# Second self-attention of a decoder: its memory products in 32-row tiles, its score products in 64-row tiles

### What does this kernel compute?

```python
def step(carry, qkv):
    M, z = carry                      # 32x32 and 32 for each head
    q, k, v = qkv                     # 64 tokens
    sq = _sigma(q)                    # elu + 1
    denom_q = jnp.sum(sq * z[:, :, None, :], axis=-1, keepdims=True) + EPS
    A_mem = jnp.matmul(sq, M) / denom_q
    scores = jnp.matmul(q, jnp.swapaxes(k, -2, -1)) * inv_sqrt_dk
    scores = jnp.where(causal, -jnp.inf, scores)
    A_dot = jnp.matmul(jax.nn.softmax(scores, axis=-1), v)
    A_s = beta * A_mem + (1.0 - beta) * A_dot
    sk = _sigma(k)
    denom_k = jnp.sum(sk * z[:, :, None, :], axis=-1, keepdims=True) + EPS
    V_prev = jnp.matmul(sk, M) / denom_k
    M_new = M + jnp.einsum('bhtk,bhtv->bhkv', sk, v - V_prev)
    z_new = z + jnp.sum(sk, axis=-2)
    return ((M_new, z_new), A_s)
```

### Which lines change?

The memory loses its zeros (`memory` is 32 x 33 per head, heads `g` above each other in the partitions). It is read with one 32-row product per head instead of one 128-row product per chunk, each row group `g` writing a bank of its own (`psR`); segment 1 uses the banks 2 to 5, segment 0 the banks 4 to 7. The update of the memory is one VectorE operation instead of four. The spread keys hold two heads, not four, and a score product is 64 rows high. `psP` and `psB` move to the banks 6 and 7, which `psR` shares; new waits guard this. The score maximum becomes a stage of its own, the key spreading too, and the lists of stages are put in another order.

```diff
-        self.memory = ph.sb("memory", [P, DC, HC * (DK + 1)])
+        self.memory = ph.sb("memory", [P, DC, DK + 1])
-        self.kdiag_flat = store[:, 4 * F:6 * F]
-        self.kdiag = self.kdiag_flat.rearrange("p (b c s g t) -> p b c s g t", b=2, c=DC, s=2, g=HC)
+        self.kdiag_flat = store[:, 4 * F:5 * F]
+        self.kdiag = self.kdiag_flat.rearrange("p (b c s g t) -> p b c s g t", b=2, c=DC, s=2, g=2)
...
-        psT, psA, psB, psP = ps[:, 0], ps[:, 1], ps[:, 2], ps[:, 5]
-        psS = ps[:, 3:5].rearrange("p b n -> p (b n)")
-        psM = (ps[:, 6:8].rearrange("p b (c n) -> p (b c) n", c=2)[:, :, 0:HC * (DK + 1)]
-               .rearrange("p c (g n) -> p c g n", g=HC))
+        psT, psA, psP, psB = ps[:, 0], ps[:, 1], ps[:, 6], ps[:, 7]
+        psS = ps[:, 2:4].rearrange("p b n -> p (b n)")
+        psR = [ps[:, first:first + HC, 0:DC * (DK + 1)].rearrange("p g (c n) -> p g c n", c=DC) for first in (4, 2)]
+        psU = ps[:, 4, 0:DC * (DK + 1)].rearrange("p (c n) -> p c n", c=DC)
...
 # VectorE, remember
-                    for g in range(HC):
-                        r = slice(g * DK, (g + 1) * DK)
-                        block = memory[r].rearrange("p c (g n) -> p c g n", g=HC)[:, :, g]
-                        nc.vector.tensor_tensor(block, psM[r, :, g], block, ALU.add).then_inc(m_ready, 1)
+                    nc.vector.tensor_tensor(memory[:], psU, memory[:], ALU.add).then_inc(m_ready, 1)
...
-            run_stages(dve, [(4, shift), (3, read_memory(0)), (5, low_a), (4, sums), (3, remember(0)), (2, sigma_q),
-                             (1, low_xn), (0, statistics), (4, combine), (3, read_memory(1)), (2, sigma_k),
+            run_stages(dve, [(4, tops), (3, read_memory(0)), (4, shift), (5, low_a), (3, remember(0)), (2, sigma_q),
+                             (4, sums), (1, low_xn), (0, statistics), (2, sigma_k), (3, read_memory(1)), (4, combine),
                              (5, residual), (3, remember(1)), (1, once(context_weights)),
...
-            run_stages(act, [(3, keep_sk), (5, high_a), (4, exponentials), (2, keep_q), (4, keep_pT), (1, high_xn),
-                             (2, keep_k), (2, keep_v), (0, normalise), (3, once(high_context)), (5, each(high_w2)),
+            run_stages(act, [(3, keep_sk), (5, high_a), (2, keep_q), (4, exponentials), (2, keep_k), (1, high_xn),
+                             (4, keep_pT), (2, spread_k), (2, keep_v), (0, normalise), (3, once(high_context)), (5, each(high_w2)),
...
 # TensorE, read_memory(s)
                     if s == 0:
-                        freed(pe, m_ready, t, 2 * HC, 2 * HC, back=1)
+                        freed(pe, m_ready, t, 2, 2, back=1)
+                        freed(pe, mixed_ready, t)
+                        freed(pe, x_added, t, back=3)
+                        reached(pe, k_read, t, HC, HC)
                     else:
-                        reached(pe, m_ready, t, HC, 2 * HC)
+                        reached(pe, m_ready, t, 1, 2)
+                        freed(pe, pT_ready, t, 2, 2, back=1)
                     for c in range(DC):
-                        mm = nc.tensor.matmul(psM[:, c].rearrange("p g n -> p (g n)"),
-                                              skq[:, p, c, 2 * s:2 * s + 2], memory[:, c], start=True, stop=True)
+                        for g in range(HC):
+                            r = slice(g * DK, (g + 1) * DK)
+                            mm = nc.tensor.matmul(psR[s][:, g, c], skq[r, p, c, 2 * s:2 * s + 2], memory[r, c],
+                                                  start=True, stop=True)
...
 # TensorE, local_scores
                 for c in range(DC):
-                    for s in range(2):
-                        mm = nc.tensor.matmul(psS[rows[s], c * HC * SEG:(c + 1) * HC * SEG], qT[:, p, c, rows[s]],
-                                              kdiag[:, p, c, s], start=False, stop=c % 2 == 1)
+                    for half, r in enumerate(rows):
+                        for s in range(2):
+                            mm = nc.tensor.matmul(psS[rows[s], (half * DC + c) * P:(half * DC + c + 1) * P],
+                                                  qT[r, p, c, rows[s]], kdiag[r, p, c, s], start=False, stop=c == DC - 1)
...
-            run_stages(pe, [(3, turn_sk), (3, read_memory(0)), (5, turn_a), (2, queries), (4, turn_probs), (3, sum_update(0)),
-                            (1, turn_xn), (2, keys), (4, attend), (3, read_memory(1)), (2, values),
+            run_stages(pe, [(3, turn_sk), (3, read_memory(0)), (5, turn_a), (2, queries), (3, sum_update(0)), (2, keys),
+                            (1, turn_xn), (4, turn_probs), (2, values), (3, read_memory(1)), (4, attend),
                             (5, out_projection), (3, sum_update(1)), (3, local_scores)])
```

More of the change, by code:

```diff
@@ L1239, in heads, with by_group @@
             return ap.rearrange("t (n k) -> t n k", k=DK)
-        def by_chunk(ap):
-            return ap.rearrange("t (c n k) -> t c n k", c=DC, k=DK)
+        def by_group(ap):
+            return ap.rearrange("t (c g k) -> t g c k", c=DC, k=DK)
         def for_each(ap):
-            return ap.rearrange("t (c n) -> t c n", c=DC).unsqueeze(3).to_broadcast([SEG, DC, HC, DK])
+            return ap.rearrange("t (g c) -> t g c", c=DC).unsqueeze(3).to_broadcast([SEG, HC, DC, DK])
         def once(stage):
@@ L1383, in stage @@
                     reached(dve, readout, t, s + 1, 2)
-                    flat_den = den[:, s].rearrange("p (c n) -> p c n", c=DC)
-                    nc.vector.tensor_scalar(flat_den, psM[:, :, :, DK], 1e-6, None, ALU.add).then_inc(den_ready, 1)
+                    flat_den = den[:, s].rearrange("p (g c) -> p g c", c=DC)
+                    nc.vector.tensor_scalar(flat_den, psR[s][:, :, :, DK], 1e-6, None, ALU.add).then_inc(den_ready, 1)
                     reached(dve, den_ready, t, s + 1, 2)
@@ L1388, in stage @@
                     reached(dve, rden_ready, t, s + 1, 2)
-                    nc.vector.tensor_tensor(by_chunk(v_prev[here]), psM[k_rows, :, :, 0:DK], for_each(rden[k_rows, s]),
+                    nc.vector.tensor_tensor(by_group(v_prev[here]), psR[s][k_rows, :, :, 0:DK], for_each(rden[k_rows, s]),
                                             ALU.mult).then_inc(vprev_ready, 1)
@@ L1396, in stage @@
                                             ALU.subtract).then_inc(vd_ready, 1)
-                    nc.vector.tensor_tensor(rden_b[q_rows, s], rden[q_rows, s], beta[q_rows], ALU.mult).then_inc(beta_ready, 1)
+                    nc.vector.tensor_tensor(rden_b[q_rows, s].rearrange("t (g c) -> t g c", c=DC),
+                                            rden[q_rows, s].rearrange("t (g c) -> t g c", c=DC),
+                                            beta[q_rows].rearrange("t (c g) -> t g c", c=DC), ALU.mult).then_inc(beta_ready, 1)
                     reached(dve, beta_ready, t, s + 1, 2)
                     freed(dve, a_ready, t)
-                    nc.vector.tensor_tensor(by_chunk(from_memory[here, p]), psM[q_rows, :, :, 0:DK],
+                    nc.vector.tensor_tensor(by_group(from_memory[here, p]), psR[s][q_rows, :, :, 0:DK],
                                             for_each(rden_b[q_rows, s]), ALU.mult).then_inc(fm_ready, 1)
@@ L1407, in stage, with tops, shift @@
                     reached(dve, u_psum, t, s + 1, 2)
-                    for g in range(HC):
-                        r = slice(g * DK, (g + 1) * DK)
-                        block = memory[r].rearrange("p c (g n) -> p c g n", g=HC)[:, :, g]
-                        nc.vector.tensor_tensor(block, psM[r, :, g], block, ALU.add).then_inc(m_ready, 1)
-                return stage
-            def shift(t, p):
+                    nc.vector.tensor_tensor(memory[:], psU, memory[:], ALU.add).then_inc(m_ready, 1)
+                return stage
+            masked = psS.rearrange("t (n k) -> t n k", n=H)
+            def tops(t, p):
                 reached(dve, scores, t)
                 freed(dve, shifted, t)
-                masked = psS.rearrange("t (n k) -> t n k", n=H)
                 nc.vector.tensor_reduce(top[:, p], masked, AX_X, ALU.max).then_inc(top_ready, 1)
+            def shift(t, p):
                 reached(dve, top_ready, t)
@@ L1432, in sums @@
                 reached(dve, inv_ready, t)
-                nc.vector.tensor_tensor(inv_r[:, p], inv[:, p], rest[:], ALU.mult).then_inc(invr_ready, 1)
+                by_chunk = "p (c r n) -> p c r n"
+                nc.vector.tensor_tensor(inv_r[:, p].rearrange(by_chunk, c=DC, n=2),
+                                        inv[:, p].rearrange("p (r c n) -> p c r n", c=DC, n=2),
+                                        rest[:].rearrange(by_chunk, c=DC, n=2), ALU.mult).then_inc(invr_ready, 1)
             def combine(t, p):
@@ L1516, in keep_k, with spread_k @@
                 nc.scalar.activation(relu[:, 1], view, ACT.Relu).then_inc(k_relu, 1)
+            def spread_k(t, p):
                 freed(act, scores, t)
```

(13 more changed lines are left out.)

### What did one profiled run look like?

One profiled execution on the slowest core, in us unless ns is written; L12 is line 12 of the kernel. 1 busy time (PEld: TensorE's weight loads), 2 busy tenths in 40 slices (PEclk: granted clock), 3 DMA queues, 4 the chain that ended last, 5 costly groups with the idle time before them and its releaser, 6 DMA issues. The chain is left out here.

```text
span 1139.5 us, 24541 instructions; the slowest of 8 cores (1133.5 to 1139.5 us)
## 1 busy us (share of the span) xinstructions
PE 1004.7 (88%) x9466; PEld 665.0 (58%) x9466; DVE 781.1 (69%) x1569; ACT 648.2 (57%) x1422; POOL 367.2 (32%) x635
## 2 busy tenths in 40 slices
PE   4999977899989859888779999999998688889997
PEld 2454425676666424444457868686876365457885
DVE  4436325589999636899638888899988645475653
ACT  3334237776666548989856656666554144227763
POOL 2433422022344126798611031212121245242000
PEclk9999997999999979999989999999999968989999
DMA  8402600000000050000020000100000061003651
GB/s 272 141 1 83 212 1 1 1 2 1 2 1 2 1 194 1 1 1 1 1 81 2 2 2 3 39 2 2 2 2 2 3 208 38 1 2 119 196 156 48
DMA packets 13452, 52.20 MB, mean 46 GB/s; under 512 B 2635, under 2 KB 2891, under 8 KB 10008
## 3 DMA queue, kind: packets, MB, share of 16 engines
q1 hardware_dynamic: 12904, 47.49, 12.8%
q10 hardware_dynamic: 432, 3.15, 0.9%
HBM read 49.58 MB, written 1.05 MB: 44 GB/s over the span
## 5 line engine op out<-in xcount | busy, mean ns | idle before, releaser
L643 ACT ACTIVATE x_probs<-x_banks,x_ntop 128x77 f32<-128x77 f32 x256 | 79.2, 335 | 22.5 <-DVE x_ntop L525 22.5
L1297 POOL TENSOR_TENSOR a_rs<-a_mv,all_eps 128x1 f32<-128x1 f32 x16 | 3.0, 190 | 204.0 <-DVE a_mv L1346 204.0
L1102 PE MATMUL f_banks<-store_first,f_qxT 128*128 128x512 bf16 x128 | 41.6, 409 | 21.9 <-ACT f_qxT L1038 21.9
L1112 PE MATMUL f_banks<-store_store,f_qhT 128*128 128x512 bf16 x256 | 57.9, 379 | 2.3 <-DVE all_x L1023 1.5
L2084 DVE TENSOR_TENSOR store_store<-store_store 128x1024 bf16<-128x1024 f32 x30 | 37.2, 1241 | 28.0 <-ACT store_store L2134 27.9
L643 ACT ACTIVATION_READ_ACCUMULATOR x_probs<-x_banks,x_ntop 128x1 f32 x256 | 55.1, 215 | 0.0
L987 DVE SCALAR_TENSOR_TENSOR f_hid<-f_banks,store_scale,f_b 128x512 f32<-128x512 f32 x64 | 45.3, 745 | 13.4 <-DMA f_b<-in_b_f 8.9
L1638 PE MATMUL a_banks<-a_xh,store_wh 128*128 128x128 bf16 x512 | 50.4, 222 | 3.2 <-ACT a_v L1531 1.8
L2389 PE MATMUL l_banks<-all_x,store_store 128*128 128x256 bf16 x384 | 48.4, 277 | 4.2 <-DVE all_x L2112 3.2
L1638 PE MATMUL a_banks<-a_xl,store_wh 128*128 128x128 bf16 x512 | 50.5, 222 | 0.0
L1638 PE MATMUL a_banks<-a_xh,store_wl 128*128 128x128 bf16 x512 | 50.2, 221 | 0.0
(11 more groups left out here) (380 smaller groups left out, 3027.5 us busy)
## 6 DMA issues: line engine op xcount, KB each, us to landing
store_store<-in_w_f SPq DMA_DIRECT2D x32, 512.0 KB, 4.6
store_store<-in_w_f SPq DMA_DIRECT2D x8, 1024.0 KB, 15.0
all_x<-in_x SPq DMA_DIRECT2D x16, 256.0 KB, 3.2
store_store<-in_w_x SPq DMA_DIRECT2D x4, 1024.0 KB, 9.4
store_store<-in_w_a ACTq DMA_DIRECT2D x3, 1024.0 KB, 11.0
store_store<-in_w_x0q SPq DMA_DIRECT2D x1, 1024.0 KB, 8.1
store_store<-in_w_x0k SPq DMA_DIRECT2D x1, 1024.0 KB, 10.8
store_store<-in_w_x0v SPq DMA_DIRECT2D x1, 1024.0 KB, 13.0
```

What stands on the lines that cost most here:

```text
L643: e = nc.scalar.activation(probs[:, p, h], psS(j)[:, n], ACT.Exp, bias=ntop[:, p, h:h + 1], accum_out=total[:, p, h:h + 1])
L1102: mm = nc.tensor.matmul(psH(n), qxT[:, p, c, :], ffn.up(c)[:, n * D:(n + 1) * D], start=c == 0, stop=c == DC - 1)
L1112: mm = nc.tensor.matmul(psY, qhT[:, p, c, :], ffn.down(c), start=c == 0, stop=c == FC - 1)
```

### How fast was the old version?

| | before |
|---|---|
| time, median of 3 runs | 1141.67 us (1141.2 to 1142.63) |
| the profiled execution's own time / its span | 1141.28 / 1139.5 us |
| spans of the eight cores | 1133.5 to 1139.5 us |
| TensorE busy, whole span | 1004.7 us (88%) |
| VectorE / ScalarE / GpSimd busy | 781.1 / 648.2 / 367.2 us (69% / 57% / 32%) |

### What was predicted before the run?

TensorE was taken to bound the second attention. Savings of 0.85 (scores) and 0.9 (reads) less 0.2 (waits) made 1.55 us a round, 25 us in sixteen: 1141.7 to 1117, shaded to 1116 us, between 1104 and 1136.

### What happened to the run time?

Run time stayed within half a per cent, up by 0.43%.

The kernel after takes 1146.75 us, median of 5 runs (1145.93 to 1149.05), against 1141.67 us before (1141.2 to 1143.29 in 5 runs beside it). The ratio is 1.0043, 95% interval 1.0029 to 1.0058: slower by 0.4%, where 2.2% faster was forecast. The profiled execution took 1146.52 us, its span on the slowest core, core 2, is 1144.7 us.

A forecast was written before the change was run, and what follows sets the result against it.

The forecast's parts named there:

- a read of 32 passes of 33 columns takes 0.6 us, near the 0.46 us of the update: Memory reads on TensorE: 0.6 us each instead of 1.07 us, saving 0.45 us, twice a round.
- The strongest other way: Memory reads: weight loads go one after the other, 0.85 us more a round, 1155 us; slower by over 0.2% had chance 0.15.
- the new orders cost 0.2 us of waits a round: Stage orders of the second attention: tighter waits, charged at 0.2 us a round against the savings.
- a bonus: Pipeline ends: shorter chains fill and drain the pipeline faster, so the forecast was shaded from 1117 to 1116 us.
- The clock: TensorE in the second attention: taken as busy at the full granted clock, with no term for a lower one.
- The score products: Score products on TensorE: 32 passes of 128 columns in four quadrants, 1.88 to about 1.0 us, saving 0.85 us a round.
- VectorE's update: Memory update on VectorE: four operations of 290 ns to about one, twice a round, nearly 1.8 us less.

### Why was the prediction wrong?

The main cause of the measured outcome is that two parts of the change, each of little weight alone, are costly together. One is the memory part: the memory without zeros, its reads in 32-row products, the banks and waits that go with them, and the single update operation. The other is the new order of the stages. With the short score products and the new order, but the old memory, the kernel took 1133.5 us, ratio 0.9914 to before. With the short score products and the memory part, but the old order, it took 1133.4 us, ratio 0.9913. With everything it took 1146.75 us, ratio 1.0043. Either one alone leaves the gain that the score products bring, 0.9%; both turn it into a loss of 0.4%. I foresaw neither half of the reason: the new reads are not shorter, so the memory part had nothing to give, and with the new order it keeps TensorE at half the clock for about 15 of the first 60 us.

The second attention has sixteen rounds. Call the first three the start, the next twelve the middle and the rest the end; as means of the eight cores these took 53.1, 231.3 and 30.5 us before and 60.3, 226.1 and 34.5 us after. My sum gave the middle 18.6 us, and 5.2 were gained. It gave the start and the end 6.2 us together, and 11.1 were lost.

**The step that failed in every round: "a read of 32 passes of 33 columns takes 0.6 us, near the 0.46 us of the update".** It took 1.03 us, as long as the read of eight passes that it replaced (0.91 to 1.01 us from start to start). I took the floor from a product with 32 weight columns and added little for 128, and I set it against 1.07 us, the length of a row that overlaps the next product. Run with 64 weight columns instead of 128, in a kernel that leaves the query half of the read out, the same 32 passes took 0.59 us. Dropping the zero blocks cut the streamed columns from 132 to 33, but the weights that are loaded are the 128 token columns either way, and they are loaded four times as often, in four row groups. One load of 32 rows by 128 columns takes 187 ns (median), one of 128 rows by 128 columns in the kernel before 190 ns. This fits the Trainium skill, "TensorE: Matmul & The Clock Gate", section "LDWEIGHTS (loading the stationary operand)": "A 32×128 weight load takes the same time as a 128×128 weight load"; the trace agrees, with 187 against 190 ns. The term was 0.9 us a round, 14 us in all, and came to nothing; in the middle, where the clock was full, the kernel with the memory part is even 4.0 us longer than the one without (226.1 against 222.1).

**The strongest other way, in which row groups load one after the other (1.8 us a read), was wrong too.** It was sized by a projection's 56 ns a pass, which are bf16 products. Going from 64 to 128 columns adds 54 ns to one fp32 load (133 to 187 ns), so 128 columns cost about 108 ns by this estimate, and 32 such loads in a row some 3.4 us. They took 1.03 us: the four groups load side by side. The other side came all the same, by a path that I had not priced.

**The second step that failed: "the new orders cost 0.2 us of waits a round".** The cost was not in the round but at the ends. In the middle the new order alone saved 1.7 us. But in the first rounds, before the first out products are in flight, nothing covers VectorE's chain between the second read and the second update: TensorE waited 3.0 and 1.9 us, where before it waited 0.4 and 0.6. With the order alone the kernel took 1146.5 us, ratio 1.0032, and its start grew from 53.1 to 57.1 us. My sum multiplied one round by sixteen and even gave the ends a bonus.

**The clock was put at nothing.** Behind or at the end of a wait of 3.0 us the kernel after ran at a granted clock of 0.5, or 1.2 GHz, for about 10 us on four cores and about 7 on the others. With the order alone, or with the order and the short scores, the same wait was there (2.96 us) and the clock was low for only some 3.4 us of the whole start. Count as lost clock the length of a stretch times the missing clock: at the start the whole change lost 7.7 us, without its memory part 1.7, and the two starts differ by 5.5 us (60.3 and 54.8). With the old order and the memory part the start took 52.8 us and lost 1.7. So at the start the waits of the order and the memory part are needed together. At the end the whole change lost 8.5 us and without the memory part 3.4, but the short scores alone lost 6.6 there, with neither; there the cause is less clear.

What the clock costs shows within one program. With the value products put behind the second read for the first three tiles, the kernel took 1141.6 us, ratio 0.9993, and all its cores waited 2.46 us at the same place. Two kept the full clock and had a start of 53.0 us, four lost 3.4 us of clock and took 56.1, two lost 6.8 and took 58.9.

The Trainium skill, "TensorE: Matmul & The Clock Gate", section "What's actually happening", says that "the default state is throttled, and activity releases the throttle"; the runs agree that a pause of TensorE comes ahead of the low stretches. Which feature of the memory part lengthens them, the 32-row products themselves or something else in it, was not separated. Two things narrow it. With the memory part and the old order the clock fell behind waits of only 0.5 and 1.1 us around a 32-row read, where the kernel before waited 1.77 us behind a 128-row read and kept 1.00. And with half the weight columns, reads of 0.59 us, the start still lost 5.8 us and the end 7.0, so it is not the length of the read alone.

**The score products: right.** 0.85 us a round was forecast, 0.84 measured (1.88 to 1.04 us). Changed alone, they brought the kernel to 1132.2 us, ratio 0.9906, the lowest of all that was run, though its interval (0.9889 to 0.9924) holds the two of 0.991 as well. The gain was 10 to 11 us and not 13.6: VectorE held TensorE up by 0.5 us in each of four rounds, which became 0.7 us longer, and the end became 1.5 us longer at a lower clock. Some 2 of these 10 to 11 us are not the products' own, as they come from what follows the attention.

**VectorE's update: right in size, of little worth.** Four operations of 290 ns became one of 280 ns, but the operation was seldom what TensorE waited for. With it, in the old order, the four long rounds of the short scores are gone, and that kernel still took 1133.4 us, no less than the scores alone.

**A small cost that I missed.** From the eighth round on, six rounds after the change take 19.03 us, not 18.71, about 2 us in all. VectorE's small product of the reciprocals with beta meets an addition on GpSimd there. Timeline of the kernel after, core 2:

```profile
762.62 1.39 POOL L1313 TENSOR_TENSOR all_own<-all_own,a_picked 128x512 f32<-128x512 f32 x1
762.80 1.25 DVE L1397 TENSOR_TENSOR a_rden_b<-a_rden,store_beta 64x16 f32<-64x16 f32 x1
764.09 0.69 DVE L1402 TENSOR_TENSOR a_from_memory<-a_banks,a_rden_b 64x512 f32<-64x512 f32 x1
...
764.93 0.46 PE L1633 MATMUL a_banks<-store_vd,store_store 64*32 64x33 f32 x32 [0.24 <-DVE a_from_memory L1402]
```

The product of 64x16 takes 1.25 us, until GpSimd's addition ends, where its usual length is 0.18; TensorE's update waits 0.24 us for it. The Trainium skill, "SBUF — State Buffer", section "SBUF: two separate sides", calls the port pair of these two engines "an exclusive lock", which a VectorE operation with two SBUF inputs meets against a GpSimd operation that reads SBUF; this row agrees. The kernel before and those that lack the new order or the memory part have no such meeting: the operation has a mean of 163 ns in the same stretch before, and takes 181 ns at most in the others (two cores of each).

### What carries over to other kernels?

Dropping zeros shortened the score products, which loaded 64 weight columns for 256 streamed ones, and not the reads, which loaded 128 for 132: before a product is cut into row tiles, look at which operand is the weights and how often its full width must now be loaded. A pipeline's price is not one round times the number of rounds: read the first and the last rounds of a new order on their own, with the stages of the missing tiles crossed out, as a wait there can also bring a lower clock for several times its length. When parts of a change can be had one by one, test them so, and in pairs: here the score products alone were worth 0.9%, beside them the new order or the new memory took nothing noticeable from that, and the two together made the whole a loss.

### What was not expected of the hardware?

- A 32-row fp32 product of 33 columns took 32 ns a pass with 128 weight columns and 18 ns (0.59 us / 32) with 64, four row groups in turn. The update, with 32 weight columns, 64 rows and the same 33 columns, takes 12 ns (0.39 us from start to start / 32).
- After waits of equal length (2.96 and 3.00 us) at the same place in the program, TensorE's clock fell at once to 0.5 for 10 us on a core of one kernel and stayed at 1.00 on a core of another, until the next wait; in one program and one execution, two cores parted in the same way.
- With 32-row reads in the program the clock fell to half behind waits of 0.5 and 1.1 us; without them it stayed at 1.00 behind one of 1.77 us.
- An addition of 1.39 us on GpSimd held a VectorE product of 0.18 us for 1.25 us.
